# Self-attention steps: next batch's key matmuls issued before the scores instead of after them

**Trace summary.** One profiled execution on the slowest core, in us unless ns is written; L12 is line 12 of the kernel. 1 busy time (PEld: TensorE's weight loads), 2 busy tenths in 40 slices (PEclk: granted clock), 3 DMA queues, 4 the chain that ended last, 5 costly groups with the idle time before them and its releaser, 6 DMA issues.

```text
span 2373.0 us, 36116 instructions
## 1 busy us (share of the span) xinstructions
PE 2168.3 (91%) x13420; PEld 1159.6 (49%) x13420; DVE 1942.8 (82%) x2255; ACT 1354.9 (57%) x2968; POOL 1434.7 (60%) x714
## 2 busy tenths in 40 slices
PE   8999999999988888888888898888887899999999
PEld 5666665575533333333333333333332466666557
DVE  6666657647699999999999999999999666665674
ACT  4555553434566766767677676767665455555333
POOL 3333322213488989989898988989897243334130
PEclk9999999999999999999999999999998899999999
DMA  3000001000200000000000000000000000000000
GB/s 131 1 1 1 1 18 40 1 1 0 93 13 1 1 4 5 14 1 1 3 5 14 1 1 1 7 3 1 1 1 14 1 1 1 1 1 1 0 1 18
DMA packets 9402, 24.17 MB, mean 10 GB/s; under 512 B 1360, under 2 KB 5808, under 8 KB 8208
## 3 DMA queue, kind: packets, MB, share of 16 engines
q1 hardware_dynamic: 9232, 21.87, 2.5%
HBM read 20.82 MB, written 1.05 MB: 9 GB/s over the span
## 4 chain that ended last, share of the span: by engine, by line
PE 49%; DVE 30%; issue 18%; ACT 2%; POOL 1%; DMA 0%; DVEq 0%; POOLq 0%
DVE ps L1311 14%; DVE arena L1316 8%; PE ps L385 6%; PE ps L368 5%; PE ps L396 5%; PE ps L409 5%; PE ps L688 4%; PE ps L1068 3%; PE ps L1000 3%; PE ps L416 2%; PE ps L373 2%; PE ps L663 2%; DVE arena L757 2%; PE ps L650 2%; DVE arena L759 2%
## 5 line engine op out<-in xcount | busy, mean ns | idle before, releaser
L1424 POOL TENSOR_TENSOR arena<-arena 128x1280 f32<-128x1280 f32 x256 | 757.9, 2965 | 119.5 <-DVE arena L1316 119.5
L1316 DVE TENSOR_TENSOR_SCAN arena<-arena,ps 128x640 f32<-128x640 f32 x512 | 761.3, 1487 | 17.7
L1068 PE MATMUL ps<-arena,rep 32*128 32x320 f32 x2048 | 420.1, 486 | 149.6 <-DVE arena L1316 140.1
L1239 ACT ACTIVATE arena<-ps 128x638 f32<-128x638 f32 x512 | 358.5, 700 | 296.7 <-PE ps L1060 283.5
L603 POOL TENSOR_TENSOR arena<-arena 128x1024 f32<-128x1024 f32 x128 | 242.3, 1893 | 413.4 <-DVE arena L522 413.4
L1060 PE MATMUL ps<-arena,rate 32*128 32x320 f32 x2048 | 420.1, 487 | 0.0
L1311 DVE TENSOR_TENSOR ps<-ps,arena 128x640 f32<-128x640 f32 x512 | 415.1, 811 | 3.7 <-PE ps L1068 3.5
L483 ACT ACTIVATE arena<-ps,arena 128x256 f32<-128x256 f32 x512 | 235.5, 473 | 258.3 <-DVE arena L516 258.3
L291 DVE COPY arena<-ps 128x512 f32<-128x512 f32 x436 | 288.4, 684 | 111.7 <-PE ps L409 75.0
L1068 PEld LDWEIGHTS ps<-arena,rep 32*128 32x128 f32 x2048 | 156.3, 185 | 416.6 <-DVE arena L1316 339.4
L288 ACT ACTIVATE arena<-ps 128x512 f32<-128x512 f32 (+2 forms) x380 | 200.6, 530 | 220.5 <-PE ps L668 74.6
(11 more groups left out here) (167 smaller groups left out, 3364.0 us busy)
## 6 DMA issues: line engine op xcount, KB each, us to landing
bq<-in_bq SPq DMA_DIRECT2D x5, 1024.0 KB, 7.3
bo<-in_bo SPq DMA_DIRECT2D x3, 1024.0 KB, 13.6
m<-in_mtaps SPq DMA_DIRECT2D x4, 512.0 KB, 6.4
resid<-in_x SPq DMA_DIRECT2D x4, 256.0 KB, 4.2
wk<-in_wk SPq DMA_DIRECT2D x2, 512.0 KB, 4.3
wv<-in_wv SPq DMA_DIRECT2D x2, 512.0 KB, 7.2
wo<-in_wo SPq DMA_DIRECT2D x2, 512.0 KB, 8.3
wf<-in_wf SPq DMA_DIRECT2D x2, 512.0 KB, 9.2
```

The lines of the kernel that those rows point to most:

```text
L1068: mm = nc.tensor.matmul(ps_u(n, k), rep[rows, q * 8:q * 8 + 8, :].rearrange("p e n -> p (e n)"), B["u"][rows, p, i, :], start=True, stop=True)
L1239: nc.scalar.activation(B["da"][:, n % DEEP, :, 1:SEQ], ps_dt_pair[:, :, 1:SEQ], ACT.Exp).then_inc(s["da"], 1)
L1316: nc.vector.tensor_tensor_scan(whole(B["h"], n % HDEEP), whole(B["da"], n % DEEP), ps_dbu(n), 0.0, ALU.mult, ALU.add).then_inc(s["h"], 1)
L1424: nc.gpsimd.tensor_tensor(both, both, B["csb"][:, p:p + 1, :].to_broadcast([P, 4, SEQ]), ALU.mult).then_inc(s["hc"], 2)
```

**Timings so far.**

| | before |
|---|---|
| median of 3 runs | 2372.45 us (2372.07 to 2372.45) |
| the profiled execution's own time | 2374.76 us |
| span of the profiled execution | 2373.0 us |
| TensorE matmul busy | 2168.3 us (91%) |
| VectorE busy | 1942.8 us (82%) |
| ScalarE busy | 1354.9 us (57%) |
| GpSimd busy | 1434.7 us (60%) |
| mean granted TensorE clock | 0.988 |

**Task.**

```python
def attention(x, ctx, wq, wk, wv, wo, bo):      # x and ctx: layer_norm of the residual, (8, 256, 128)
    q, k, v = x @ wq, ctx @ wk, ctx @ wv        # split into 16 heads of 64
    sim = jnp.einsum('bhid,bhjd->bhij', q, k) * scale
    attn = jax.nn.softmax(sim, axis=-1)
    out = jnp.einsum('bhij,bhjd->bhid', attn, v)
    return out.reshape(b, n, HEADS * D_HEAD) @ wo + bo
x = x + attention(layer_norm(x, g1, b1), layer_norm(x, g1, b1), wq1, wk1, wv1, wo1, bo1)
...
```

**Patch.** In both the TensorE and the VectorE program of a step, the keys of the next batch (matmuls and their copy out of bank 7) are put in front of the scores and their maxima. Nothing else is altered; ScalarE's and GpSimd's programs stay as they are.

```diff
@@ self_tensor, slot @@
             def slot(b, st):
                 T = b * STEPS + st
-                if T + 2 < steps:
-                    scores(T + 2)
                 use = key_of(s, b, st)
                 if use is not None:
                     pe.wait_ge(s["key_free"], use[0] * STEPS + use[1])
...
                     if done > 2 * first:
                         pe.wait_ge(s["res"], done)
                     key(*use, 7)
+                if T + 2 < steps:
+                    scores(T + 2)
                 use = output_of(s, b, st)
@@ self_vector, slot @@
             def slot(b, st):
                 T = b * STEPS + st
-                if T + 2 < steps:
-                    maxima(T + 2)
                 use = key_of(s, b, st)
                 if use is not None:
                     key(*use, 7)
+                if T + 2 < steps:
+                    maxima(T + 2)
                 if T + 1 < steps:
                     inverse(T + 1)
```

**Effect.** Run time went up by 0.58%.

The changed kernel took 2386.0 us (median; 2384.41 to 2387.99) against 2372.45 us before: ratio 1.0058, 95% interval 1.004 to 1.0075. It is slower by 13.5 us. The prediction said 2380, which is 7.5 us slower, with a range of 2374 to 2386: the direction was right, the size was not, and the measured median lies at the upper edge of the range.

The account below looks back on a forecast made before the run. TensorE was taken to bound both self-attention stages, with the other engines' work hidden. From 2372.5 us, plus 11 for residual waits and minus 3 for saved tile-shape switches, it predicted about 2380 us, range 2374 to 2386.

Parts of the forecast that it names:

- What bounds these stages: In both self-attention stages TensorE bounds the time, its groups following without a gap; vector, scalar and pool work is hidden.
- The saved switch of tile shape: Even self-attention steps: keys in front save about 0.19 us each, 10.6 us over 56; in odd steps the switch only moves.
- The transposed copy that would take half of the saving: In 30 even steps ScalarE's copy before head outputs loses its 1.2 us margin; only half the saving counts: minus 3 us.
- The price of the wait: In 26 even steps behind a projection, TensorE waits about 0.6 us for the residual add; net 0.4 to 0.45, plus 11.

**Why the direction was right and the size wrong.**

**The main cause.** The kernel became slower by 13.5 us because the next batch's keys share a PSUM bank with the output projection. In 26 of the steps a projection has just ended when the keys come, and TensorE must wait until VectorE has added it to the residual. Before, the scores stood in between and hid that add. In the trace of the changed kernel the wait is 0.65 us behind the first half of a projection (0.02 to its start, 0.49 of add, 0.14 until the keys begin; 14 times) and 0.60 behind the second, whose add takes 0.44 (12 times), and the keys behind it take 1.10 us. Before, scores and keys together took 2.12 there; now wait, keys and scores take 2.81 or 2.76: 0.69 us lost 14 times and 0.64 us 12 times, 17.3 us. With keys first in those steps alone the kernel took 17.8 us more than before; with keys first everywhere else it took 3.6 us less; and with the same order but the projections in a bank that the keys don't use it took 2363.95 us beside 2373.84. So the loss is that wait, with the slower keys behind it.

**What bounds these stages: right.** Before the change TensorE was without a matmul for only 1.9 of the 279.9 us of the first stage's window, and the pieces of TensorE time that were removed or added there make up the growth of that window (see the sum below).

**The saved switch of tile shape: right, at nearly full size.** The prediction held that a group costs about 0.19 us more when it follows one with another tile shape, and that keys in front avoid one such switch in an even step. The keys fell from 1.06 to 0.87, and scores passed to head outputs at no extra cost. In odd steps the switch moved to the values (0.86 to 1.05), as said. The Trainium skill, TensorEngine Tiling (Array Packing), section Key Properties, states that a change of tiling mode drains TensorE; the trace agrees in that such a change costs time, 0.19 to 0.2 us before keys and values.

**The transposed copy that would take half of the saving: wrong in size, and small.** The prediction expected the head outputs to catch up with ScalarE's copy and lose half of the gain. They did catch up (in the changed kernel the copy ends at 129.16, and their weights load from 129.23), but they took only 0.03 us longer, 1.91 instead of 1.88, so the even steps without a projection kept 0.17 of 0.2: about 5 us in 30 of them, where 3 were counted. That the copy is the cause of the 0.03 is read from these times; no run moved the copy alone.

**The price of the wait: the step that failed.** The prediction put the wait at about 0.6 us with signal and refill, took off 0.19 for the switch that no longer stands there, and got 0.4 to 0.45 net, 11 us in all. The wait was near that (0.65 and 0.60 against 0.6), but the 0.19 isn't saved behind a wait. The keys took 1.10 there, more than the 1.06 that they took behind scores, and not the 0.87 of keys that follow transposes without a wait. The net loss is 0.64 to 0.69, not 0.4 to 0.45: 17.3 us over 26 steps instead of 11. The price of a refill was counted inside the 0.6, where the trace has it on top. Keys that follow transposes freely begin to load their weights while the transposes still run, at 127.10, 0.27 us ahead of the group's own turn at 127.37. Behind the wait they load from 138.46, 0.03 ahead of 138.49. Behind scores, in the kernel before, they loaded from 125.85, 0.07 ahead of 125.92. In all three cases the group ends 1.13 us after its first weight load began. So a wait takes away the same early load that the change of order was to gain, and that gain can't be subtracted from the price of the wait. No run changed the load alone; this reading rests on the traces. The Trainium skill, TensorE: Matmul & The Clock Gate, section The mechanism, says that TensorE pulls a weight load ahead of matmuls in flight when it goes to another row group or to the background weight buffer. The trace agrees for the keys behind transposes, with their 0.27 us; behind the wait the load does not come early.

**The sum.** 17.3 less 30 x 0.17 is 12.2 us, beside 13.5 measured, with a 95% interval of 9.5 to 17.8. The forecast had 11 less 3: it counted 6.3 us too little for the waits and 2.1 too little for the saving, and the two misses partly cancel. In the window from the first to the last residual add of the first stage there are 13 waits (7 of 0.69, 6 of 0.64) and 13 savings of 0.17: 6.5 us, and the window grew by 6.5. That of the second stage grew by 5.1, because the kernel before had lost 1.6 us there at a lower granted clock. The stages outside them differ between the two traces by -2.5 us in the middle and by 1.6 behind; why was not looked into.

**What to carry to other kernels.**

When work is moved up in an engine's order, look at what each moved piece waits for, and at what stood between it and that wait: here the scores hid an add that only the keys needed. Price such a wait as the whole chain, the signal there, the work and the signal back, and then count the group behind it as long as it is when its weights load only after the wait (here 1.10 us and not 0.87). If the order is worth having, give the two users of a buffer different buffers: the same order with the projection in another bank was 0.46% faster than before (ratio 0.9954, 0.9939 to 0.9968).

**What the runs showed of the hardware that was not expected.**

A wait that ends just when TensorE comes free still costs. With TensorE's order alone changed, the bank for the keys came free at 150.04 us and the transposes before them ended at 150.09, so there was no idle time; still four key matmuls took 1.13 us instead of 0.87, and eight projection matmuls 2.00 instead of 1.74. In the trace both groups begin to load their weights only as their turn comes; keys of the same size that had no such wait began to load 0.27 us ahead of theirs. So a signal would have to come some 0.27 us earlier to cost nothing: an estimate from these two traces, as no run varied the time of the signal.
